# Weight of the second graph layer applied behind the first product over adj instead of ahead of it

**Trace summary.** The page is one execution under the profiler, slowest core; times in us unless marked ns, Lnnn a source line. Parts: engine busy times, 40 slices in busy tenths (PEclk is TensorE's granted clock), DMA queues, the critical chain, the costliest instruction groups (busy, mean ns, idle before and its releaser), DMA issues.

```text
span 1070.8 us, 14893 instructions
## 1 busy us (share of the span) xinstructions
PE 1050.3 (98%) x5300; PEld 879.1 (82%) x5300; DVE 838.6 (78%) x1328; ACT 720.7 (67%) x1029; POOL 336.0 (31%) x156
## 2 busy tenths in 40 slices
PE   6899999999999999999999999999999999999998
PEld 5688888888888888888888888887888888888886
DVE  6778787788787878878788787778986666598986
ACT  4866676667667667667666766857885565477775
POOL 1754445445545445445445445201000000000000
PEclk9999999999999999999999999999999999999999
DMA  9588788888888888889789779697997676699991
GB/s 201 133 210 225 211 213 206 247 212 215 246 206 222 233 211 237 217 207 244 202 212 249 219 201 335 220 372 305 424 383 306 260 273 223 228 372 403 394 398 46
DMA packets 120729, 270.95 MB, mean 253 GB/s; under 512 B 8016, under 2 KB 94800, under 8 KB 113232
## 3 DMA queue, kind: packets, MB, share of 16 engines
q1 hardware_dynamic: 118992, 269.22, 81.5%
q10 hardware_dynamic: 1664, 0.79, 0.4%
HBM read 195.00 MB, written 74.97 MB: 252 GB/s over the span
## 4 chain that ended last, share of the span: by engine, by line
PE 92%; DVE 4%; ACT 2%; issue 1%; DMA 1%; POOL 0%; SPq 0%; ACTq 0%; DVEq 0%
PE bank L970 15%; PE bank L982 10%; PE bank L1082 5%; PE bank L1084 5%; PE bank L1083 5%; PE bank L995 5%; PE bank L997 5%; PE bank L996 5%; PE bank L1010 5%; PE bank L1012 5%; PE bank L1011 5%; PE bank L1077 5%; PE bank L1079 5%; PE bank L1078 5%; PE bank L1028 1%; PE bank L1018 1%
## 5 line engine op out<-in xcount | busy, mean ns | idle before, releaser
L381 POOL TENSOR_TENSOR asplit<-turned,asplit 128x1024 fp32r<-128x1024 f32 x128 | 306.6, 2395 | 323.2 <-ACT asplit L763 323.1
L772 ACT ACTIVATE probT<-bank 128x512 fp32r<-128x512 f32 x256 | 139.0, 595 | 189.9 <-PE bank L982 189.6
L523 DVE TENSOR_SCALAR_CACHE_REDUCE slots<-bank 128x1024 f32<-128x1024 f32 x128 | 156.3, 1222 | 104.6 <-PE bank L970 103.9
L970 PE MATMUL bank<-keys,qsplit 128*128 128x512 f32 x768 | 200.2, 397 | 6.6 <-DVE slots L523 4.7
L549 DVE TENSOR_TENSOR probT<-bank,probT 128x512 fp32r<-128x512 f32 x256 | 163.4, 679 | 26.4 <-ACT probT L772 25.1
L970 PEld LDWEIGHTS bank<-keys,qsplit 128*128 128x128 f32 x768 | 142.3, 189 | 37.3 <-issue 3.4
L543 DVE STREAM_TRANSPOSE turned<-adj_raw 128x1024 f32<-128x1024 f32 x128 | 159.0, 1242 | 1.2 <-DMA adjT<-turned 0.9
L763 ACT ACTIVATE asplit<-turned 128x1024 fp32r<-128x1024 f32 x128 | 135.5, 1058 | 31.4 <-PE bank L1012 29.6
L781 ACT ACTIVATE slots<-slots,small 128x1024 f32<-128x1024 f32 x128 | 147.6, 1154 | 0.5 <-DVE small L530 0.3
L982 PEld LDWEIGHTS bank<-ident,slots 128*128 128x128 f32 x1024 | 119.9, 140 | 17.0 <-issue 0.2
L982 PE MATMUL bank<-ident,slots 128*128 128x128 f32 x1024 | 133.0, 273 | 0.0
(11 more groups left out here) (160 smaller groups left out, 1785.8 us busy)
## 6 DMA issues: line engine op xcount, KB each, us to landing
adj_raw<-in_adj_dram SPq DMA_DIRECT2D x128, 512.0 KB, 8.5
adjT<-turned SPq DMA_DIRECT2D x128, 512.0 KB, 5.4
slots<-adjT SPq DMA_DIRECT2D x32, 2048.0 KB, 9.8
adj_raw<-adjT SPq DMA_DIRECT2D x24, 2048.0 KB, 9.5
xw_dram<-xw_new SPq DMA_DIRECT2D x14, 256.0 KB, 8.4
xb<-in_x_dram SPq DMA_DIRECT2D x32, 64.0 KB, 6.7
x_dram<-xb SPq DMA_DIRECT2D x8, 256.0 KB, 6.7
keys<-xw_dram SPq DMA_DIRECT2D x2, 1024.0 KB, 11.1
```

What stands on the lines that cost most here:

```text
L381: nc.gpsimd.tensor_tensor(a_lo[n % 2], turned[n % NT], a_hi[n % 2].bitcast(f32), ALU.subtract)\
L523: nc.vector.tensor_scalar(slot[slot_of[b][j][i]], scores_of(n)[:, :], -1.0, None, ALU.mult, ALU.min, accum_out=pmin[:, v:v + 1]).then_inc( ...
L970: last = mm(sco_ps[:, 512 * f:512 * (f + 1)], a, k[:, col:col + 512], start=s, stop=e)
```

**Starting point.**

| what | value |
|---|---|
| time, median of 3 runs | 1072.9 us (1072.02 to 1073.2) |
| the profiled execution's own time | 1072.59 us |
| its span | 1070.8 us |
| TensorE matmul (PE) busy | 1050.3 us, 98% |
| VectorE (DVE) busy | 838.6 us, 78% |
| ScalarE (ACT) busy | 720.7 us, 67% |
| GpSimd (POOL) busy | 336.0 us, 31% |
| chain that ended last | PE 92%, DVE 4%, ACT 2% |

**Reference program.**

```python
h = relu(layernorm(x))                                  # first layer
S = (h @ W_l) @ (h @ W_r).T                             # 4096 x 4096 scores
x = x + adj @ h + gamma * (softmax(S) @ h @ W_h @ W_g)
h = relu(layernorm(x))                                  # second layer
scale = sum(d_list * filt * d_list, axis=0)
x = x + adj @ (scale[:, None] * (adj @ (h @ weight))) + bias
```

**Change tried.** The rectified, normalised rows themselves become the stationary operand: adj @ h is formed first, and the weight multiplies its finished blocks in `rows2`. The turn by four transposes there becomes four matmuls with the weight, which give rows just as well. `norm_turn`, `times_weight`, `relu_out`, `xw_high` (ScalarE) and `xw_low` (VectorE) go; `h2_high` (ScalarE, two activations) and `h2_low` (GpSimd) come. Names xw_* become h2_*; waits are moved to match.

```diff
...
+            def h2_low(c):
+
+                pool.wait_ge(h2_hi_ok, c + 1)
+                if c < BLOCKS - 1:
+                    wait(pool, h2_kept, 32 * c)
+                    hi, lo = h2_new[:, 0], h2_new[:, 1]
+                else:
+                    hi, lo = block_tiles(h2_hi, c), block_tiles(h2_lo, c)
+                nc.gpsimd.tensor_tensor(lo, hn[:, :, :], hi.bitcast(f32), ALU.subtract).then_inc(h2_lo_ok, 1)
...
                 if n >= 16 and n % 16 == 14:
                     keep_x1(n // 16 - 1)
+                if n >= 16 and n % 16 == 15:
+                    h2_low(n // 16 - 1)
...
-            def xw_low(c):
-                dve.wait_ge(xw_hi_ok, c + 1)
...
-                nc.vector.tensor_tensor(lo, misc[0].rearrange("p (j d) -> p j d", j=CT), hi.bitcast(f32), ALU.subtract)\
-                  .then_inc(xw_lo_ok, 1)
...
-            def relu_out(c):
-                act.wait_ge(h2_raw, c + 1)
-                nc.scalar.activation(h2T[:, :], misc[1], ACT.Relu).then_inc(h2T_ok, 1)
-
-            def xw_high(c):
-                act.wait_ge(xw_raw, c + 1)
+            def h2_high(c):
+
+                act.wait_ge(hn_ok, c + 1)
                 if c < BLOCKS - 1:
-                    wait(act, xw_kept, 32 * c)
-                hi = xw_new[:, 0] if c < BLOCKS - 1 else block_tiles(xw_hi, c)
-                nc.scalar.activation(hi, misc[0].rearrange("p (j d) -> p j d", j=CT), ACT.Copy).then_inc(xw_hi_ok, 1)
+                    wait(act, h2_kept, 32 * c)
+                hi = h2_new[:, 0] if c < BLOCKS - 1 else block_tiles(h2_hi, c)
+                nc.scalar.activation(hi, hn[:, :, :], ACT.Relu)
+                nc.scalar.activation(hn[:, :, :], hn[:, :, :], ACT.Relu).then_inc(h2_hi_ok, 1)
...
-                if n >= 32 and n % 16 == 0 and n <= ONE + 16:
-                    xw_high(n // 16 - 2)
...
-                if 0 <= c < BLOCKS and at == 15:
-                    relu_out(c)
+                if 0 <= c < BLOCKS and at == 14:
+                    h2_high(c)
                 if 0 <= c < BLOCKS and at == 13:
                     std2(c)
                 if 0 <= n - TR_LAG < ONE:
...
-            def norm_turn(c):
-                pe.wait_ge(hn_ok, c + 1)
-                pe.wait_ge(att_ok, 2 * c + 1)
...
-                for j in range(CT):
-                    last = tr(misc[1][:, P * j:P * (j + 1)], hn[:, j, :], ident[:, :])
-                last.then_inc(h2_raw, 1)
-
-            def times_weight(c):
-                pe.wait_ge(h2T_ok, c + 1)
-                pe.wait_ge(att_ok, 2 * c + 2)
-                for j in range(CT):
-                    last = mm(misc[0][:, P * j:P * (j + 1)], h2T[:, P * j:P * (j + 1)], w1_sb[:, :], start=True, stop=True)
-                last.then_inc(xw_raw, 1)
...
             def rows2(k):
                 pe.wait_ge(acc_out, BLOCKS + k + 1)
...
-                turn_rows(k)
+                if DONE[k][1] == "y":
+
+                    for j in range(CT):
+                        last = mm(misc[k % 2][:, P * j:P * (j + 1)], uT[:, P * j:P * (j + 1)], w1_sb[:, :],
+                                  start=True, stop=True)
+                    last.then_inc(rows_raw, 1)
+                else:
+                    turn_rows(k)
...
```

More of the change, by code:

```diff
@@ L68, in preln_attention_graph_kernel @@
         adjT = nc.dram_tensor("adjT", [BLOCKS, 2, 2, P, LU * UE], f32).ap()
-        xw_dram = nc.dram_tensor("xw_dram", [2, P, TILES, D], f32).ap()
+        h2_dram = nc.dram_tensor("h2_dram", [2, P, TILES, D], f32).ap()
         x1_dram = nc.dram_tensor("x1_dram", [BLOCKS, P, ROWS], f32).ap()
@@ L81, in preln_attention_graph_kernel @@
         uT = sb("uT", [P, ROWS])
-        h2T = uT
         oT = sb("oT", [P, ROWS])
@@ L86, in preln_attention_graph_kernel @@
         outb = [hn[:, :, :], oT[:, :].rearrange("p (j d) -> p j d", j=CT)]
-        xw_new = sb("xw_new", [P, 2, CT, D], f32r)
+        h2_new = sb("h2_new", [P, 2, CT, D], f32r)
         bias_sb = sb("bias_sb", [P, D])
@@ L105, in preln_attention_graph_kernel @@
         keyT_hi, keyT_lo = keys[:, 0:N], keys[:, N:2 * N]
-        xw_hi = keyT_hi.rearrange("p (t d) -> p t d", d=D)
-        xw_lo = keyT_lo.rearrange("p (t d) -> p t d", d=D)
+        h2_hi = keyT_hi.rearrange("p (t d) -> p t d", d=D)
+        h2_lo = keyT_lo.rearrange("p (t d) -> p t d", d=D)
         pT_hi, pT_lo = probT[:, 0:UE], probT[:, UE:2 * UE]
@@ L152, in preln_attention_graph_kernel @@
         rows_stats = sem("rows_stats"); var2_ok = sem("var2_ok"); std2_ok = sem("std2_ok"); hn_ok = sem("hn_ok"); x1_ok = sem("x1_ok")
-        h2_raw = sem("h2_raw"); h2T_ok = sem("h2T_ok"); xw_raw = sem("xw_raw"); xw_hi_ok = sem("xw_hi_ok")
-        xw_lo_ok = sem("xw_lo_ok"); xw_kept = sem("xw_kept"); xw_back = [sem(f"xw_back{i}") for i in range(2)]
+        h2_hi_ok = sem("h2_hi_ok")
+        h2_lo_ok = sem("h2_lo_ok"); h2_kept = sem("h2_kept"); h2_back = [sem(f"h2_back{i}") for i in range(2)]
         loaded2 = [sem(f"loaded2_{i}") for i in range(5)]
@@ L259, in keep_rows, with keep_h2, h2_half @@
                 sp.dma_start(x1_dram[c], xb_all[:, c % 2].rearrange("p j d -> p (j d)")).then_inc(xb_kept[c % 2], 16)
-            def keep_xw(c):
-                sp.wait_ge(xw_lo_ok, c + 1)
+            def keep_h2(c):
+                sp.wait_ge(h2_lo_ok, c + 1)
                 for s in range(2):
-                    sp.dma_start(block_tiles(xw_dram[s], c), xw_new[:, s].bitcast(f32)).then_inc(xw_kept, 16)
-            def xw_half(h):
-                sp.wait_ge(xw_kept, 32 * (4 if h == 0 else 7))
+                    sp.dma_start(block_tiles(h2_dram[s], c), h2_new[:, s].bitcast(f32)).then_inc(h2_kept, 16)
+            def h2_half(h):
+                sp.wait_ge(h2_kept, 32 * (4 if h == 0 else 7))
                 sp.wait_ge(sco_raw, ONE - 8 if h == 0 else ONE)
-                for s, t in ((0, xw_hi), (1, xw_lo)):
+                for s, t in ((0, h2_hi), (1, h2_lo)):
                     if h == 0:
-                        sp.dma_start(t[:, 0:HT, :].bitcast(f32), xw_dram[s][:, 0:HT, :]).then_inc(xw_back[0], 16)
+                        sp.dma_start(t[:, 0:HT, :].bitcast(f32), h2_dram[s][:, 0:HT, :]).then_inc(h2_back[0], 16)
                     else:
                         dst = t[:, HT:TILES, :].bitcast(f32).rearrange("p (j k) d -> p j (k d)", k=4)
-                        src = xw_dram[s][:, HT:TILES, :].rearrange("p (j k) d -> p j (k d)", k=4)
-                        sp.dma_start(dst[:, :, 0:3 * D], src[:, :, 0:3 * D]).then_inc(xw_back[1], 16)
+                        src = h2_dram[s][:, HT:TILES, :].rearrange("p (j k) d -> p j (k d)", k=4)
+                        sp.dma_start(dst[:, :, 0:3 * D], src[:, :, 0:3 * D]).then_inc(h2_back[1], 16)
             def load2(m):
@@ L325, in _ @@
                 if n == 120:
-                    xw_half(0)
+                    h2_half(0)
                 if n == 122:
@@ L333, in _ @@
                 if n == 130:
-                    xw_half(1)
+                    h2_half(1)
                     for m in range(3, 10):
@@ L339, in _ @@
                 if n >= 32 and n % 16 == 1:
-                    keep_xw(n // 16 - 2)
+                    keep_h2(n // 16 - 2)
                 if n >= 32 and n % 16 == 0:
@@ L605, in norm_second @@
                 link(nc.vector.reciprocal(mom[:, 1, :], mom[:, 0, :]))
-                wait(dve, h2_raw, c)
+                wait(dve, h2_lo_ok, c)
                 for j in range(CT):
@@ L673, in _ @@
                     c, at = n // 16 - 1, n % 16
-                    if c >= 1 and at == 0:
-                        xw_low(c - 1)
                     if 0 <= c < BLOCKS:
@@ L798, in acc_take @@
                 act.wait_ge(unit_done, UNITS * (c + 1))
-                wait(act, xw_raw, c)
+                wait(act, rows_raw, c)
                 nc.scalar.activation(uT[:, :].rearrange("p (j q r) -> p j q r", j=CT, q=NQ), columns(acc_ps), ACT.Copy)\
@@ L835, in take2 @@
                 act.wait_ge(unit_done, ONE + y)
[L836 to L839, removed]
+                act.wait_ge(rows_raw, BLOCKS + k)
                 ps = one[Y_BANK[c] if kind == "y" else OUT_BANK[c]]
@@ L1023, in att_rows @@
                 if g == 0:
-                    wait(pe, h2T_ok, c)
+                    pe.wait_ge(q_split, min(c + 2, BLOCKS))
+                    wait(pe, att_ok, 2 * c)
                 else:
@@ L1029, in att_rows @@
                 last.then_inc(att_raw, 1)
-            def norm_turn(c):
-                pe.wait_ge(hn_ok, c + 1)
-                pe.wait_ge(att_ok, 2 * c + 1)
-                if c + 2 < BLOCKS - 1:
-                    pe.wait_ge(q_split, c + 3)
-                for j in range(CT):
-                    last = tr(misc[1][:, P * j:P * (j + 1)], hn[:, j, :], ident[:, :])
-                last.then_inc(h2_raw, 1)
-            def times_weight(c):
-                pe.wait_ge(h2T_ok, c + 1)
-                pe.wait_ge(att_ok, 2 * c + 2)
-                for j in range(CT):
```

(16 more changed lines are left out.)

**Effect.** About level: a run takes 0.36% less time than it did.

The changed kernel takes 1068.88 us (median of 7 runs, 1068.38 to 1069.52) against 1072.95 us (median of 7, 1072.02 to 1073.2): a ratio of 0.9964, 95% interval 0.9954 to 0.9974. That is 4.1 us less where 7.2 us less were forecast, and 0.9 us above the range.

A forecast was written before the change was run, and what follows sets the result against it. TensorE was taken to bound the kernel wherever the change acts: 10.9 us removed, 3.7 us added, net 7.2 us less, 1072.9 - 7.2 = 1065.7 us, 8 times in 10 between 1064.0 and 1068.0 us.

The forecast's parts named there:

- TensorE bounds the kernel: Both stages: TensorE busy 90.00 of 90.00 us and 266.49 of 271 us, so every instruction leaving its queue shortens the span.
- 1.36 us: First stage, per block: removed transposes 0.35 us, removed weight product 0.81 us, score matmuls behind either some 0.1 us each.
- The weighted turn in the second stage: Four f32 matmuls by the weight replace four transposes, eight times: 0.81 against 0.35 us, adding 0.46 us each, 3.7 us in all.
- the subtraction moved to GpSimd: Per block, VectorE loses a subtraction to GpSimd, which works 45 of 90 us; claimed to lie off the path.
- the new place of ScalarE's two activations: Together ahead of ScalarE's rounding of the turned probabilities, making it about 0.8 us later; expected to be absorbed before TensorE's 164.04 us.
- the 10.9 us to be gained: TensorE time saved in all by removing four transposes and the weight product in eight blocks, about 1.36 us a block.
- The slower case that was named: ScalarE's two activations, about 1.2 us, fully exposed in all eight blocks: 9.6 us back, about 1075.3 us; slower by over 0.2%: 0.03.
- VectorE sets the pace of the handover: Rival posed for the experiments: VectorE and ScalarE pace the handover anyway, so a shorter TensorE program gains nothing there; no chance given.

**Why the prediction had the direction right and the size wrong.**

The forecast was 7.2 us less, to 1065.7 us; measured were 4.1 us less, 1068.88 us.

- That TensorE bounds the kernel, and what leaves its queue shortens the span, was true inside the first stage: of the eight blocks of 512 rows seven end there, and in five of these TensorE came 1.33 to 1.37 us earlier, where 1.36 us had been read from the starts of neighbouring matmuls.
- The weighted turn in the second stage was priced at 0.46 us more than the four transposes, 3.7 us in all. Measured were 3.37 us, 0.42 us a turn: a little too dear.
- The step that failed: that the subtraction moved to GpSimd and the new place of ScalarE's two activations lie off the path and are absorbed. It is the main cause of the outcome: TensorE then waits for a late VectorE, and 3.51 us of the 10.9 us to be gained were lost, 0.61 us in block 4, 1.15 us in block 7 and 1.75 us in block 8. The step rested on one ordinary cycle of block 1, where it is true (the rounding of the turned probabilities came 0.56 us later there, set-up taken off, where 0.8 us was forecast, and TensorE did not wait), and spoke for all blocks.
- Block 4 loses its part through ScalarE. Its activations stand in a cycle that also holds two units of adj @ h, the rounding of the turned probabilities comes late, and TensorE waits 0.31 us. With the activations one cycle later block 4 gained 1.37 in place of 0.75 us; with the subtraction given back to VectorE it stayed at 0.75 us. The kernel before shows that there was no room: ScalarE had idled 0.39 us ahead of that rounding in block 1, and not at all in block 4 (L763 its rounding of adj, L772 that of the turned probabilities):

```profile
419.95 1.06 ACT L763 ACTIVATE asplit<-turned 128x1024 fp32r<-128x1024 f32 x1 [2.49 <-PE bank L1012]
420.91 1.07 ACT L772 ACTIVATE probT<-bank 128x512 fp32r<-128x512 f32 x2
```

- In blocks 7 and 8 the second stage's remainders (a tile less its rounded half) have begun on VectorE. They read two tiles in SBUF, and beside GpSimd's subtraction they took 1.95 and 2.31 in place of 1.23 us. With the subtraction cut to one column in those blocks they took 1.23 us and the kernel 1067.15 us; this overlap is worth 1.60 us of the 3.51 us. I had counted GpSimd's idle time as free, from the first stage's 45 of 90 us, although the bias addition, already in the kernel before, took 3.33 us in its last block and 1.30 us in the others, and a remainder beside it 1.96 us:

```profile
678.69 1.30 POOL L388 TENSOR_TENSOR xb<-xb,bias_sb 128x512 f32<-128x512 f32 x1
...
740.28 3.33 POOL L388 TENSOR_TENSOR xb<-xb,bias_sb 128x512 f32<-128x512 f32 x1 [60.29 <-DVE hn L608]
742.74 1.96 DVE L634 TENSOR_TENSOR qsplit<-slots,qsplit 128x1024 fp32r<-128x1024 f32 x1 [0.26 <-ACT qsplit L831]
```

- The other 1.3 us of blocks 7 and 8 are ScalarE's order and, in block 8, VectorE's normalisation. With the subtraction on VectorE, moving the activations one cycle later brought the gain of block 7 from 0.94 to 1.37 us. In block 8 the early activations cost 0.85 us by the starts, at the remainder that waits for ScalarE's rounding. The four transposes of block 8 gave back nothing of their 0.45 us, because TensorE came to a wait for VectorE right behind them (0.72 us, 0.27 us before); with the normalisation ahead of it cut short the wait fell by 0.30 us and block 8 gained 0.30 us. Against these stand 0.39 us gained at a unit where the kernel before itself had been held up.
- The later order alone did not make block 8 whole, as it moves two of GpSimd's operations beside VectorE's remainders. With the later order and both of GpSimd's operations in block 8 cut short, block 8 gained 1.44 us, but 0.47 us of that at the unit just named, so reaching the forecast 1.36 us there is in part luck. The kernel then took 1065.10 us. The bias addition was not cut short alone.
- The slower case that was named, 9.6 us for activations exposed in all eight blocks, did not come: their order cost 0.61 us in block 4, 0.43 us in block 7 and 0.85 us in block 8, and nothing in the other five. That VectorE sets the pace of the handover whatever the others do holds for the 0.45 us of block 8's transposes alone.

A kernel that keeps all the work, with the subtraction on VectorE and the activations one cycle later, took 1065.92 us.

**What to carry to other kernels.**

A gain read on the bounding engine is good for each stretch in which the others keep up: count it block by block, and look at the cycles with double work and at the handover of stages, not at one ordinary cycle. What leaves the queue right ahead of a wait for another engine gives nothing back. In this kernel GpSimd's idle time was free only where VectorE's large instructions beside it did not read two tiles in SBUF; a duration that is more than twice its usual in the trace before (here 3.33 against 1.30 us) already shows where they collide. When work is moved to an engine earlier in its order, ask what that engine will wait for there, and what stands behind it.

**What the runs showed of the hardware that was not expected.**

GpSimd and VectorE waited for each other whole instructions at a time, however small one was. With both of GpSimd's operations in block 8 cut to 4 elements a partition, its bias addition was still recorded with 2.26 us and its subtraction with 1.19 us, beside VectorE's remainders of 1.22 us. In the first stage of the kernel before, a VectorE instruction of 4 columns with both inputs in SBUF took 1.77 us from 350.14 us on, and ended as GpSimd's subtraction beside it ended, at 351.9 us; the shortest of its kind took 0.19 us. VectorE's large instructions in the first stage read at most one tile in SBUF, and neither engine was slowed by them: GpSimd's 128 subtractions of 1024 columns took 2.40 us in the mean after and before.

The set-up is not the same in each execution. In the profile of the changed kernel TensorE's granted clock was 0.50 from 10 to 15 us (1.2 GHz, the lower of its two levels) and 0.83 in the mean of the first 30 us, where the kernel before had 1.00 all through these 30 us; in both TensorE was busy for 1.06 of the 5 us ahead of that, with a wait of 4.7 to 4.8 us for the weights. It came out of the set-up 0.91 us later. In the six other profiles it came out between 0.49 us earlier and 0.75 us later than before, though the clock fell to 0.50 or 0.51 from 10 to 15 us in five of them. The earliest, with the subtraction on VectorE, had 1.00 from 40 to 50 us, where the kernel before had 0.66 from 40 to 45 us: its score matmuls started about 0.23 us apart there in place of 0.43 us, and it gained 1.4 us in that stretch. Why the clock fell in one execution and not in another was not tried.
